# One attention row of a GRU kernel: its route to all partitions, and the order of two VectorE operations

**Profiler page.** The page is one execution under the profiler, slowest core; times in us unless marked ns, Lnnn a source line. Parts: engine busy times, 40 slices in busy tenths (PEclk is TensorE's granted clock), DMA queues, the critical chain, the costliest instruction groups (busy, mean ns, idle before and its releaser), DMA issues.

```text
span 2159.5 us, 37742 instructions
## 1 busy us (share of the span) xinstructions
PE 2092.6 (97%) x10632; PEld 1734.2 (80%) x10632; DVE 1775.7 (82%) x5264; ACT 1260.3 (58%) x2135; POOL 1072.5 (50%) x866
## 2 busy tenths in 40 slices
PE   7888899999999999999999999999999999999999
PEld 7777799997777777777777777777777777777778
DVE  7999899997777777877777877777787777777787
ACT  1000121115777777777777777777777777777776
POOL 0000033324666666666666666666666666666664
PEclk9999999999999999999999999999999999999999
DMA  9999999997342343234234323423432342333320
GB/s 408 430 430 430 426 429 429 428 429 273 130 162 97 121 142 125 97 130 161 97 121 139 128 97 128 163 97 121 141 126 97 127 164 97 121 136 131 113 82 11
DMA packets 76704, 416.67 MB, mean 193 GB/s; under 512 B 4088, under 2 KB 4216, under 8 KB 55304
## 3 DMA queue, kind: packets, MB, share of 16 engines
q1 hardware_dynamic: 76680, 416.40, 49.8%
HBM read 415.04 MB, written 1.34 MB: 193 GB/s over the span
## 4 chain that ended last, share of the span: by engine, by line
PE 83%; DMA 9%; DVE 5%; issue 2%; ACT 1%; POOL 0%; SPq 0%; DVEq 0%; POOLq 0%; ACTq 0%
DMA pair_buf<-in_pair 9%; PE xg_ps L459 4%; PE xg_ps L461 4%; PE r_ps L469 4%; PE xg_ps L460 4%; PE hg_ps L465 4%; PE u_ps L469 4%; PE r_ps L460 4%; PE u_ps L461 4%; PE r_ps L459 4%; PE r_ps L461 4%; PE u_ps L460 4%; PE u_ps L466 4%; PE r_ps L466 4%; PE hg_ps L469 4%; PE r_ps L465 4%
## 5 line engine op out<-in xcount | busy, mean ns | idle before, releaser
L321 POOL TENSOR_TENSOR x_lo<-pair_buf,x_hi 128x512 fp32r<-128x512 f32 (+1 forms) x394 | 500.0, 1269 | 627.0 <-ACT x_hi L681 627.0
L348 POOL TENSOR_TENSOR ua<-u,att_bc 128x512 f32<-128x512 f32 (+1 forms) x399 | 505.1, 1266 | 33.3 <-ACT u L672 31.6
L663 ACT ACTIVATE xg_ps<-xg_ps,w_nat 128x512 f32<-128x512 f32 (+1 forms) x399 | 259.9, 651 | 363.8 <-PE xg_ps L461 363.7
L859 DVE SCALAR_TENSOR_TENSOR keep<-ua,h_ps 128x512 f32<-128x512 f32 (+1 forms) x398 | 268.6, 675 | 233.1 <-POOL ua L348 231.2
L880 DVE TENSOR_TENSOR h_lo<-h_ps,h_hi 128x512 fp32r<-128x512 f32 (+1 forms) x397 | 269.8, 680 | 83.5 <-ACT h_hi L677 81.6
L672 ACT ACTIVATE u<-u_ps,gate_bias 128x512 f32<-128x512 f32 (+1 forms) x410 | 278.9, 680 | 89.7 <-PE u_ps L469 89.7
L667 ACT ACTIVATE r<-r_ps,gate_bias 128x512 f32<-128x512 f32 (+1 forms) x410 | 278.6, 679 | 73.1 <-PE r_ps L469 58.4
L875 DVE SCALAR_TENSOR_TENSOR xg_ps<-hg_ps,w_nat,r 128x512 f32<-128x512 f32 (+1 forms) x399 | 293.6, 736 | 1.4 <-PE xg_ps L487 0.8
L869 DVE TENSOR_TENSOR h_ps<-xg_ps,keep 128x512 f32<-128x512 f32 (+1 forms) x396 | 272.1, 687 | 13.9 <-DVE xg_ps L864 0.4
L864 DVE TENSOR_TENSOR xg_ps<-ua,xg_ps 128x512 f32<-128x512 f32 (+1 forms) x399 | 269.8, 676 | 4.7 <-ACT xg_ps L663 3.4
L424 PE MATMUL h_ps<-w_att,pair_buf 128*128 128x129 f32 x1600 | 226.1, 285 | 38.3 <-DMA pair_buf<-in_pair 34.4
(11 more groups left out here) (112 smaller groups left out, 4342.8 us busy)
## 6 DMA issues: line engine op xcount, KB each, us to landing
pair_buf<-in_pair SPq DMA_DIRECT2D x70, 2560.0 KB, 17.6
pair_buf<-in_pair SPq DMA_DIRECT2D x78, 1280.0 KB, 8.8
att_bc<-att_dram SPq DMA_DIRECT2D x77, 1280.0 KB, 7.1
pair_buf<-in_pair SPq DMA_DIRECT2D x10, 1536.0 KB, 14.6
pair_buf<-in_pair SPq DMA_DIRECT2D x10, 1024.0 KB, 16.6
att_bc<-att_dram SPq DMA_DIRECT2D x1, 768.0 KB, 5.3
w_nat<-in_w_all SPq DMA_DIRECT2D x1, 515.5 KB, 26.7
att_dram<-attT_lo SPq DMA_DIRECT2D x2, 256.0 KB
```

The source lines that it names most:

```text
L321: nc.gpsimd.tensor_tensor(x_lo[s][:, cols], x[:, cols], x_hi[s][:, cols].bitcast(F32), ALU.subtract)\
L348: nc.gpsimd.tensor_tensor(ua_sb[q][:, cols], u_sb[q][:, cols], att_bc[g][:, c, t % TC, cols], ALU.mult)\
```

**Starting point.**

| what | value |
|---|---|
| median of three runs | 2160.55 us (2160.19 to 2160.97) |
| the profiled execution's own time | 2161.34 us |
| its span in the trace | 2159.5 us |
| PE busy, share of the span | 2092.6 us, 97% |
| DVE busy | 1775.7 us, 82% |
| ACT busy | 1260.3 us, 58% |
| POOL busy | 1072.5 us, 50% |
| granted TensorE clock | 0.999 |

**Task.**

```python
aw = jnp.einsum('bti,hi->bth', targets, W_w) + W_b
att = jax.nn.softmax(jnp.sum(aw * history_states, -1, keepdims=True), axis=1)
xu, xr, xg = (jnp.einsum('bth,oh->bto', history_states, w) + b for w, b in ...)   # three input projections
def step(h, xs):
    xu_t, xr_t, xg_t, a_t = xs
    u = sigmoid(xu_t + h @ hu_w.T + hu_b) * a_t
    r = sigmoid(xr_t + h @ hr_w.T + hr_b)
    g = tanh(xg_t + r * (h @ hg_w.T + hg_b))
    return (1.0 - u) * h + u * g, None
h, _ = lax.scan(step, zeros, ...)                       # 200 steps
out = concatenate([h, targets[:, 0]], -1) @ ln2_w.T + ln2_b
```

**Patch.** The broadcast of row 1 of group 1's attention is issued before the store to `att_dram`, with `attT_lo` in SBUF as its source: the one partition that holds this row is read for each of the 128 destination partitions. The store, and the broadcast of rows 2 to 4 from `att_dram`, follow as before. On VectorE the subtraction that gives the low part of group 1's first state comes ahead of group 0's product (ua - 1) * h, with the same waits.

```diff
             for g in range(G):
                 sp.wait_ge(a_v, 2 * (UNITS - BODY + (2 * g + 1) * TC))
                 load_x(g, 0, 2 if g == 0 else 0)
+            sp.wait_ge(attT_lo_out, 2)
+            sp.wait_ge(xl_done, LEAD)
+            sp.dma_start(att_bc[1][:, 0, 1:2, :], attT_lo[1:2, 1:2, :].to_broadcast([1, P, N])).then_inc(att_one_in, DMA)
             store_att_lo(1)
             sp.wait_ge(att_out, 3 * DMA)
-            sp.wait_ge(xl_done, LEAD)
-            sp.dma_start(att_bc[1][:, 0, 1:2, :], att_dram[1, 1:2, :].partition_broadcast(P)).then_inc(att_one_in, DMA)
             sp.dma_start(att_bc[1][:, 0, 2:TC, :], att_dram[1, 2:TC, :].partition_broadcast(P))\
                 .then_inc(att_in[1][0], DMA)
...
             dve.wait_ge(pre_step, 3 * LEAD)
+            low_state(1, FULL, MAIN)
             keep_part(MAIN, 0, h_pre, FULL, 1)
-            low_state(1, FULL, MAIN)
             new_part(MAIN, 0, FULL)
```

**Outcome.** The kernel needs nearly the same time, 0.33% more.

The changed kernel takes 2168.04 us (median of 7 runs, 2167.27 to 2168.23) against 2160.77 us for the kernel before beside it (7 runs, 2160.19 to 2161.16). The ratio is 1.0033 (95% interval 1.0024 to 1.0043): 7.3 us slower.

The account below looks back on a forecast made before the run. It took TensorE, 97% busy, as the bound, so only its idle gaps count. The late row starting GpSimd's ua 5 to 6 us later gave 2165.6 to 2166.5 us; forecast 2166.2 us, range 2158.5 to 2171.0 us.

Parts of the forecast that it names:

- One partition at the rate of one DMA engine's share, 27 GB/s: Row broadcast from one SBUF partition: served at one of 16 engine shares of 430 GB/s, 262144 bytes take 9.7 us.
- The landing 13.0 us after issue, or up to 1 us sooner: Attention row's DMA: 3.9 + 9.1 us after issue, at 524.1, or up to a microsecond sooner as no DRAM is read.
- 5 to 6 us: GpSimd's ua, waiting for the row: starts this much later than at 518.15, and everything behind it moves along.
- A lower clock at the restart, "which would add some": TensorE after the wait for the row: idle for over 6 us, it may restart at a lower clock; no size given.
- At most 1.83 us to win from TensorE's two gaps, 0.61 us before the matmul with h_lo and 1.22 us before the candidate's: TensorE's idle near the change: closing both gaps wins at most 1.83 us, 0.08%, giving 2158.7 us.
- "Putting the low part first should take most of the 0.61": VectorE's new order: removes most of the 0.61 us TensorE idles before the matmul that needs h_lo.

**Why the prediction was right, and where its sizes were off.**

The main cause of the 7.3 us: the attention row, copied to 128 partitions out of a single SBUF partition, landed 11.5 us after its issue where the copy from DRAM took 3.9 us, so that GpSimd's multiplication, and behind it VectorE and TensorE, started 4.7 us later: some 7.6 us more on the way, against an issue only 3.0 us earlier. When the same 256 KB were read from 128 partitions instead of one (which leaves out the broadcast), they landed in 2.9 us and the kernel took 2159.65 us against 2161.55 us for the kernel before: the loss was gone. The lower TensorE clock after the long wait added 1.8 us in the trace.

- **One partition at the rate of one DMA engine's share, 27 GB/s: right in the number.** The prediction took the opening stage's 430 GB/s over 16 engines as the rate of a single source. With half the bytes the landing came 4.8 us sooner (6.7 instead of 11.5 us), which is 27.3 GB/s, and during the wait the 16 engines, busy for 0.87 of it, moved about 27 GB/s in all. So it is not one engine that sets this rate, since nearly all of them were at work; why one source gives as much as one engine's share, no run shows. The Trainium skill's page "SBUF — State Buffer", section "Door 1: The DMA port swizzle", gives a port 27.2 GB/s; by that figure the trace agrees. Whether neighbouring partitions share this rate, as the page has it, no run here shows.
- **The landing 13.0 us after issue, or up to 1 us sooner: too long.** It took the 3.9 us of the copy from DRAM, less 0.6 us of transfer, as the fixed part, 3.3 us. Measured, the fixed part is 11.5 - 262144 bytes / 27.3 GB/s = 1.9 us. So GpSimd's multiplication was 4.7 us late and not 5 to 6 us.
- **A lower clock at the restart, "which would add some": named, not priced.** It is the term that was missing in the sum. Behind the wait nine matmuls ran 0.43 instead of 0.23 us apart. With TensorE kept busy in the wait by 24 matmuls that nobody reads, it went on at full clock and reached the next matmul with a history (x_hi) 1.9 us sooner, 0.07 us of it from an earlier start. That the forecast came so close is in part luck, as this missing term and the overlong landing partly cancelled: 2166.2 us was forecast, and 2168.0 us was measured.
- **At most 1.83 us to win from TensorE's two gaps, 0.61 us before the matmul with h_lo and 1.22 us before the candidate's: right in size.** With the row read from 128 partitions both gaps closed and the kernel was 1.9 us faster.
- **"Putting the low part first should take most of the 0.61": true of the gap, not of the time.** With the order alone the gap before the h_lo matmul closed, the next grew from 1.22 to 1.90 us, and the kernel took 2161.62 us against 2161.55 us. A gap that closes ahead of a wait with a fixed end only lengthens that wait; the 0.61 us count only if the row comes sooner as well.
- **A rival that the prediction does not name, that the store queued beside the row slows it: dropped.** With the store held back until the row had landed, the row still took 11.3 us, and the kernel 2168.31 us.

What stays open: the two profiled executions lie 6.3 us apart and the medians 7.3 us; the difference is the scatter of the executions, whose cause no trace shows. And no median shows the 1.8 us of the clock: the run that avoided the fall lost them again, most likely where VectorE left its loop, whose first iteration had been taken out for that run (2.35 us of idle there). What does show such a price in an end time is one execution of the run with half the bytes: it restarted when the kernel before does, its clock fell within a microsecond, it was 1.49 us late at the next history matmul, and its span was 1.7 us longer.

**What to carry to other kernels.**

A broadcast to all partitions whose source is one SBUF partition costs its bytes at the rate of that one source: price it by that (here 256 KB at 27 GB/s, 9.6 us), not by what 16 engines can move, and expect the way through DRAM to win at this size (here 3.1 us from the issue of the store to that of the read, and 3.9 us to the landing, against 11.5 us). Removing a hop is a gain only if what is left is not slower than the hop. Before crediting a closed gap, look for the next wait behind it whose end does not move.

**What the runs showed of the hardware that was not expected.**

TensorE's clock fell after idle times as short as 1.83 us: in the run with half the bytes it went to 0.50 within a microsecond of the restart at 522.27 and back by 526.5 us, and that execution was 2 us longer than most. In the run with the order alone an idle of 1.90 us left the matmuls at 0.23 us, in the execution that was profiled; three of its ten executions were 2 us longer, for which the clock is the likely reason, but they have no trace. The kernel before, with 1.22 us of idle there, had none such in 42 executions. So a short gap can cost more than itself, in some executions and not in others. In the changed kernel the clock was still at full level 4 us into the wait (1.00 up to 524 us) and at 0.50 from 525 us on. The Trainium skill's page "TensorE: Matmul & The Clock Gate", section "Part 1: The HAM clock gate", ties the array's clock, at half or full rate, to how busy it was lately; the rows agree as to the two levels.

A DMA issue behind a slow transfer holds the issuing engine itself: the store's issue took 6.10 us on SP behind the single-partition copy, 1.66 us behind the copy of half the bytes, 1.00 us behind the copy from 128 partitions, and 0.34 us with nothing ahead of it.
